# Attention on one core: score evictions ahead of masks and lower halves on VectorE, and W1 split at the end of attention

## What was changed

In tiles 2 to 31, VectorE evicts two chunks, makes lower half 2 of the tile before, evicts one, makes lower half 3 and the inverse of the sum, evicts one, normalises, evicts one, masks block 0, and evicts the rest; masks 1 to 3, the shift and lower halves 0 and 1 follow. ScalarE makes exponentials 2 and 3 ahead of upper halves 2 and 3. SyncE's queue takes the x1 store first, then transposes 2 and 3 of the tile before. W1 is loaded, reduced, scaled and split during the last context product instead of in setup; W2 is split at the end of setup.

```diff
--- before.py
+++ after.py
@@ -91,7 +91,6 @@
             return ctx.enter_context(nc.semaphore(name))
 
         q_scr = nc.dram_tensor("q_scr", (NT, P, 2 * DB * P), F16, kind="Internal").ap()
-        w1_scr = nc.dram_tensor("w1_scr", (P, DB * 2 * D), F16, kind="Internal").ap()
         h2_scr = nc.dram_tensor("h2_scr", (NT, P, 2 * DB * P), F16, kind="Internal").ap()
         x1_scr = nc.dram_tensor("x1_scr", (N, D), F32, kind="Internal").ap()
 
@@ -122,7 +121,7 @@
         bkb = view(KR, 48, 2, F32).rearrange("p (a n) -> p a n", a=DB)
         bvb = view(KR, 50, 2, F32).rearrange("p (a n) -> p a n", a=DB)
         bm_b = view(KR, 52, 2, F32)
-        w232, w1_s = wview(KR, 54), wview(KR, 24)
+        w232 = wview(KR, 54)
 
         key32 = view(VR, 0, 64, F32).rearrange("p (t d) -> p t d", d=D)
         xg = [rows32(R, 8 * n) for n in range(2)]
@@ -134,7 +133,7 @@
         u_b = view(R, 44, 2, F32)
         junk = [view(R, kb, 1, BF16) for kb in (46, 47, 72, 73)]
         value_scan = rows32(R, 48)
-        w2hl, w1hl = [view(r, kb, 8, F16).rearrange("p (a h d) -> p a h d", a=DB, h=2) for r, kb in ((R, 56), (KR, 8))]
+        w2hl = view(R, 56, 8, F16).rearrange("p (a h d) -> p a h d", a=DB, h=2)
 
 
         value_homes = [rows32(r, kb) for r, kb in ((R, 48), (R, 24), (VR, 48), (VR, 56))]
@@ -153,6 +152,7 @@
         sizes = view(R, 68, 4, F32)
 
 
+        w1_s = wview(R, 0)
         w1p = view(R, 32, 8, F16).rearrange("p (a h d) -> p a h d", a=DB, h=2)
         h2g = [view(r, kb, 8, F16).rearrange("p (s h a n) -> p s h a n", s=GT, h=2, a=DB)
                for r, kb in ((R, 16), (R, 24), (VR, 0), (VR, 8), (VR, 16), (VR, 24), (VR, 0), (VR, 8))]
@@ -211,8 +211,8 @@
         weight_product, weight_evacuated = sem("weight_product"), sem("weight_evacuated")
         maxima_made, maxima_shared, dve_own, scales_made = sem("maxima_made"), sem("maxima_shared"), sem("dve_own"), sem("scales_made")
         weight_hi, weight_lo, rs_made = sem("weight_hi"), sem("weight_lo"), sem("rs_made")
-        w1_stored, weights_scanned, weight_scales, dve_weights = [sem(n) for n in (
-            "w1_stored", "weights_scanned", "weight_scales", "dve_weights")]
+        w2_scanned, w2_scaled, w1_scanned, w1_scaled, w1_hi, w1_lo, dve_weights = [sem(n) for n in (
+            "w2_scanned", "w2_scaled", "w1_scanned", "w1_scaled", "w1_hi", "w1_lo", "dve_weights")]
 
         x_loaded = [sem(f"x_loaded{b}") for b in range(2)]
         key_loaded = [sem(f"key_loaded{b}") for b in range(2)]
@@ -243,7 +243,7 @@
         x_in, xb_made, x1_made, x1_stored, dve_norm = [sem(s) for s in ("x_in", "xb_made", "x1_made", "x1_stored", "dve_norm")]
         var4_made, std4_made, xn4_made, h2_hi, h2_lo, h2_turned, h2_stored = [sem(s) for s in (
             "var4_made", "std4_made", "xn4_made", "h2_hi", "h2_lo", "h2_turned", "h2_stored")]
-        w1_back, b1_in = sem("w1_back"), sem("b1_in")
+        b1_in = sem("b1_in")
         h2_back = [sem(f"h2_back{g}") for g in range(NG)]
         support_full, support_hi, support_lo = sem("support_full"), sem("support_hi"), sem("support_lo")
 
@@ -360,9 +360,6 @@
                              qst[k % 2].rearrange("p s h a n -> p s (h a n)")).then_inc(q_stored[k % 2], 16)
             for k in range(NG):
                 group_loads(k)
-                if k == 1:
-                    sp.wait_ge(weight_product, 2 * DB + 2)
-                    sp.dma_start(w1_s, w1.rearrange("(a p) d -> p a d", p=P)).then_inc(w1_in, 16)
                 if k >= 3:
                     store_queries(k - 3)
 
@@ -384,9 +381,6 @@
             def split_done(g):
                 sp.wait_ge(split_hi, g + 1)
                 sp.wait_ge(split_lo, g + 1)
-            sp.wait_ge(weight_hi, 3)
-            sp.wait_ge(weight_lo, 3)
-            sp.dma_start(w1_scr, w1hl.rearrange("p a h d -> p (a h d)")).then_inc(w1_stored, 16)
             store_queries(NG - 3)
             sp.wait_ge(value_scanned, NG)
             load_values(0)
@@ -474,32 +468,34 @@
             turn_probs(0, 2)
             turn_probs(0, 3)
             attention_loads(2)
-            for m in range(HC):
-                turn_probs(1, m)
-            attention_loads(3)
+            turn_probs(1, 0)
+            turn_probs(1, 1)
             for t in range(2, NT):
                 store_x1(t - 2)
+                turn_probs(t - 1, 2)
+                turn_probs(t - 1, 3)
+                if t + 1 < NT:
+                    attention_loads(t + 1)
+                else:
+                    sp.dma_start(w1_s, w1.rearrange("(a p) d -> p a d", p=P)).then_inc(w1_in, 16)
                 load_x(t - 1)
                 turn_h2(t - 2)
                 turn_probs(t, 0)
                 store_h2(t - 2)
-                for m in range(1, HC):
-                    turn_probs(t, m)
-                if t + 2 < NT:
-                    attention_loads(t + 2)
+                turn_probs(t, 1)
 
 
             store_x1(NT - 2)
+            turn_probs(NT - 1, 2)
+            turn_probs(NT - 1, 3)
+            load_h2(0)
+            load_h2(1)
             load_x(NT - 1)
             turn_h2(NT - 2)
+            store_h2(NT - 2)
+            sp.wait_ge(w1_hi, 1)
+            sp.wait_ge(w1_lo, 1)
             sp.dma_start(tt[0], adj[rows(0), :]).then_inc(adj5_in[0], 16)
-            for b in range(2):
-                sp.wait_ge(p_turned[b], turned_count(NT - 1, HC - 2 + b))
-            sp.wait_ge(w1_stored, 16)
-            sp.dma_start(w1p.rearrange("p a h d -> p (a h d)"), w1_scr).then_inc(w1_back, 16)
-            load_h2(0)
-            load_h2(1)
-            store_h2(NT - 2)
             sp.wait_ge(context_quarter, HC * NT)
             for g in range(2, 6):
                 load_h2(g)
@@ -569,21 +565,24 @@
                     pool.tensor_tensor(qst[k % 2][:, :, 1, o, :], q32[:, o % 2, :].rearrange("p (s n) -> p s n", s=GT),
                                        qst[k % 2][:, :, 0, o, :], ALU.subtract).then_inc(q_lo, 1)
             lower_queries(0)
-            pool.wait_ge(weights_scanned, 2)
-            pool.partition_all_reduce(gmx[:, 4:6], mx[:, 4:6], P, RMAX).then_inc(maxima_shared, 1)
-            for k in range(1, NG - 1):
+            pool.wait_ge(w2_scanned, 1)
+            pool.partition_all_reduce(gmx[:, 4:5], mx[:, 4:5], P, RMAX).then_inc(maxima_shared, 1)
+            for k in range(1, NG):
+                if k == NG - 3:
+                    pool.wait_ge(maxima_made, 2)
+                    pool.partition_all_reduce(gmx[:, 2:4], mx[:, 2:4], P, RMAX).then_inc(maxima_shared, 1)
                 lower_queries(k)
-            pool.wait_ge(maxima_made, 2)
-            pool.partition_all_reduce(gmx[:, 2:4], mx[:, 2:4], P, RMAX).then_inc(maxima_shared, 1)
-            lower_queries(NG - 1)
 
 
             def add_bias(t):
                 pool.wait_ge(x_in, 16 * t + 16)
                 pool.tensor_tensor(X, X, b2_b[:], ALU.add).then_inc(xb_made, 1)
             add_bias(0)
-            with pool.Fori(1, NT) as t:
+            with pool.Fori(1, NT - 1) as t:
                 add_bias(t)
+            pool.wait_ge(w1_scanned, 1)
+            pool.partition_all_reduce(gmx[:, 5:6], mx[:, 5:6], P, RMAX).then_inc(maxima_shared, 1)
+            add_bias(NT - 1)
 
 
             def add_conv_bias(j, b):
@@ -804,7 +803,8 @@
                                              start=(n == 0), stop=(n == 3 * DB - 1))
                             n += 1
                     last.then_inc(support_full, 1)
-            pe.wait_ge(w1_back, 16)
+            pe.wait_ge(w1_hi, 1)
+            pe.wait_ge(w1_lo, 1)
             pe.wait_ge(scores_scaled, CH * NT)
             support(0)
             pe.wait_ge(x1_made, NT)
@@ -936,10 +936,9 @@
                 if k >= 2:
                     query(k - 2, 2)
                     query(k - 2, 3)
-                if k == 3:
-                    act.wait_ge(weight_scales, 1)
-                    for w, g, staged in ((w232, G_W2, w2hl), (w1_s, G_W1, w1hl)):
-                        act.activation(staged[:, :, 0, :], w, ACT.Copy, scale=col(g)).then_inc(weight_hi, 1)
+                if k == NG - 1:
+                    act.wait_ge(w2_scaled, 1)
+                    act.activation(w2hl[:, :, 0, :], w232, ACT.Copy, scale=col(G_W2)).then_inc(weight_hi, 1)
 
 
             def upper_keys(tiles):
@@ -960,7 +959,7 @@
             query(NG - 1, 0)
             query(NG - 1, 1)
             act.wait_ge(scales_made, 2)
-            act.wait_ge(w1_stored, 16)
+            act.wait_ge(weight_lo, 2)
             act.wait_ge(q_product, DB * (NG - 1))
             upper_keys(range(GT))
             query(NG - 1, 2)
@@ -1043,8 +1042,15 @@
                             magnitudes(n)
                         for n in range(HC):
                             exponentials(n)
-                            upper_parts(idx(s), tt[s[1]], n)
+                            if n < 2:
+                                upper_parts(idx(s), tt[s[1]], n)
```

(63 more changed lines are left out.)

## What the kernel has to compute

```python
h = relu(layernorm(x))
q = h @ Wq.T + bq;  k = key @ Wk.T + bk;  v = value @ Wv.T + bv
s = (q @ k.T) / sqrt(4096) * adj
s = where(abs(s) < 1e-5, -1e9, s)
x = x + (softmax(s) @ v) @ Wm.T + bm
h = relu(layernorm(x))
x = x + adj @ (h @ W1) + b1
```

## Where the time went without the edit

| what | value |
|---|---|
| time, median of 3 runs | 2224.44 us (2222.01 to 2225.31) |
| the profiled execution, its own time | 2223.36 us |
| its span in the profile | 2221.6 us |
| TensorE busy | 2118.7 us, 95% of the span |
| VectorE busy | 1309.9 us, 59% |
| ScalarE busy | 722.9 us, 33% |
| one attention step (first exponential of a tile to that of the next, 1006.45 to 1049.65) | 43.2 us |
| VectorE busy in 43 us of the middle of attention (1006 to 1049) | 27.16 us |

### Profiler output for the unedited kernel

One profiled execution on the slowest core, in us unless ns is written; L12 is line 12 of the kernel. 1 busy time (PEld: TensorE's weight loads), 2 busy tenths in 40 slices (PEclk: granted clock), 3 DMA queues, 4 the chain that ended last, 5 costly groups with the idle time before them and its releaser, 6 DMA issues.

```text
span 2221.6 us, 25150 instructions
## 1 busy us (share of the span) xinstructions
PE 2118.7 (95%) x9736; PEld 970.7 (44%) x9736; DVE 1309.9 (59%) x1738; ACT 722.9 (33%) x922; POOL 244.4 (11%) x106
## 2 busy tenths in 40 slices
PE   8797899999999999999999999999999999999999
PEld 4444444444444444444444444444444444444444
DVE  4785556656666665666666566656663455555552
ACT  4785343343343334334333433443341200000000
POOL 0241000000000000000000000000000013333331
PEclk9899899999999999999999999999999999999999
DMA  6766447455436445643644464455447599999992
GB/s 217 261 231 176 125 103 175 109 123 156 118 101 144 142 109 123 157 117 101 144 142 109 120 157 116 102 137 151 109 82 259 161 263 267 265 264 264 265 266 64
DMA packets 532300, 360.82 MB, mean 162 GB/s; under 512 B 471840, under 2 KB 471840, under 8 KB 523808
## 3 DMA queue, kind: packets, MB, share of 16 engines
q1 hardware_dynamic: 532256, 360.24, 59.3%
HBM read 208.15 MB, written 34.60 MB: 109 GB/s over the span
## 4 chain that ended last, share of the span: by engine, by line
PE 35%; DMA 23%; DVE 19%; ACT 11%; issue 7%; SPq 5%; POOL 0%; DVEq 0%; ACTq 0%; POOLq 0%
PE ps L826 20%; DMA x_scr<-work_region 11%; DMA work_region<-work_region 10%; DVE work_region L1248 5%; ACT work_region L979 4%; PE ps L803 4%; PE ps L732 4%; ACT work_region L986 3%; DVE work_region L1246 3%; DVE work_region L1280 3%; SPq L442 3%; PE ps L752 2%; DVE rmax L1250 2%; PE ps L741 2%; DVE work_region L1254 2%
## 5 line engine op out<-in xcount | busy, mean ns | idle before, releaser
L752 PE MATMUL ps<-key_region,work_region 128*128 128x512 f16 x3072 | 678.3, 380 | 45.9 <-DVE work_region L1280 45.8
L741 PE MATMUL ps<-value_region,work_region 128*128 128x512 f16 x3072 | 668.3, 379 | 1.9 <-DMA work_region<-work_region 1.9
L752 PEld LDWEIGHTS ps<-key_region,work_region 128*128 128x128 f16 x3072 | 297.8, 98 | 417.4 <-DVE work_region L1280 65.3
L741 PEld LDWEIGHTS ps<-value_region,work_region 128*128 128x128 f16 x3072 | 300.5, 98 | 365.2 <-issue 3.2
L826 PE MATMUL ps<-key_region,value_region 128*128 128x512 f16 x2048 | 442.2, 379 | 0.0
L1254 DVE TENSOR_TENSOR work_region<-work_region 128x1024 f16<-128x1024 f32 x128 | 157.8, 1234 | 280.0 <-ACT work_region L998 280.0
L826 PEld LDWEIGHTS ps<-key_region,value_region 128*128 128x128 bf16 x2048 | 200.4, 98 | 241.6
L979 ACT ACTIVATE work_region<-work_region 128x1024 f32<-128x1024 f32 x128 | 135.2, 1056 | 337.0 <-DVE work_region L1280 336.2
L583 POOL TENSOR_TENSOR work_region<-work_region,b_b 128x512 f32<-128x512 f32 x32 | 66.8, 2088 | 1424.0 <-DMA work_region<-in_x_dram 1424.0
L1280 DVE SCALAR_TENSOR_TENSOR work_region<-ps,r_s,work_region 128x512 f32<-128x512 f32 x256 | 180.5, 744 | 17.3 <-DVE linv L1263 13.7
L986 ACT ACTIVATE work_region<-work_region,nbias,sc 128x1024 f32<-128x1024 f32 x128 | 158.4, 1238 | 90.4 <-DVE nbias L1274 90.4
(11 more groups left out here) (126 smaller groups left out, 1113.0 us busy)
## 6 DMA issues: line engine op xcount, KB each, us to landing
work_region<-in_adj_dram SPq DMA_DIRECT2D x64, 2048.0 KB, 8.4
work_region<-in_L_gnn_value_dram SPq DMA_DIRECT2D x12, 1024.0 KB, 7.5
work_region<-in_x_dram SPq DMA_DIRECT2D x8, 1024.0 KB, 6.9
value_region<-in_L_gnn_key_dram SPq DMA_DIRECT2D x8, 1024.0 KB, 9.4
q_scr<-work_region SPq DMA_DIRECT2D x8, 1024.0 KB, 5.1
work_region<-q_scr SPq DMA_DIRECT2D x32, 256.0 KB, 8.1
work_region<-in_x_dram SPq DMA_DIRECT2D x32, 256.0 KB, 2.8
x_scr<-work_region SPq DMA_DIRECT2D x32, 256.0 KB, 8.4
```

The costliest lines, as they stand in the source:

```text
L741: last = pe.matmul(bank(6 + b), pT[m][:, lh * (SC // P) + k, :], VV[:, (SC // P) * m + k, rh, :], start=(m == 0 and k == 0 and i == 0), st ...
L752: last = pe.matmul(bank(n % 4), qT[s[1]][:, lh, a, :], KT[:, rh, a, n * D:(n + 1) * D], start=(i == 0), stop=(i == 3 * DB - 1))
```

## Timing with the edit

The kernel now needs 2.9% less time.

The kernel after takes 2157.5 us (median of 4 runs, 2154.02 to 2160.83) against 2223.23 us for the kernel before in the same runs; the ratio is 0.9705, with a 95% interval of 0.9685 to 0.9726. That is 65.7 us faster; 49 us were forecast (2224 to 2175), and the time lies 5.5 us under the range. The profiled execution spans 2157.0 us, 64.6 us less than before.

What follows compares the result with a forecast made beforehand. The prediction took TensorE to bound the kernel, held up in attention by VectorE's evictions. Its terms, 43 (attention) + 4 (end) + 2 (setup) = 49 us, took 2224 to 2175 us, range 2163 to 2191 us.

Steps and rivals of the forecast that it cites:

- the step that failed: Whole kernel: TensorE bounds it, busy for 95% of the span, held up in attention by VectorE's evictions almost alone.
- the wait for the x1 store: Attention: the normalisation waited 2.73 us for this store, evictions came late, and TensorE stood 1.44 us for a score bank.
- the normalisation behind four evictions: Attention, VectorE's queue: with this move and the earlier x1 store issue, the store should have landed before the normalisation.
- VectorE's work in the score half: Attention: evictions, two lower halves, one mask block, normalisation and small operations take about 13 us of some 21 us.
- Three masks behind the scores: Attention: three of four mask blocks go under the context products, leaving one of 3.25 us between evictions.
- the recorded wait of 1.44 us: Attention: TensorE's wait for a score bank; nearly all such waits go in 30 changed tiles, 43 us gained.
- few more from smoother streaming: Attention: perhaps a few us gained beyond the 43 us; not included in the sum.
- The wait of 4.6 us for the stored h2: End of attention: goes because those loads move up, and the clock of 0.92 recovers; 4 us in the sum.
- The W1 chain: Last context products: reducing, scaling and splitting W1 takes 15 to 20 us against 20 us cover, giving back up to 3 us.
- Setup: 2 us forecast: Setup: loses a load, a store and some VectorE and ScalarE work, against a late W2 split; 2 us gained.
- The strongest way to the other side: Attention: lower halves 2 and 3 some 9 us late cost 2 us a tile, about 2240 us; slower given 0.05.

## Looking back

### Why the prediction was right about the direction and wrong about the bound and the size

**The main cause.** Most of the 65.7 us came because the store of x1 is issued ahead of the 2 MB adjacency load (and the small query load that follows it) instead of behind them, so that it lands in 2.3 us instead of 8.4 us (3.2 us with that move alone). With that one move in the kernel before, and VectorE's list untouched, the kernel took 2171.6 us instead of 2222.6 us, and attention 1284.8 us, as in the full change (1284.6 us, against 1338.2 us before). That is 51.0 us of the 65.7 us; moving the split of W1 and the loads at the end gave about 8 us, and the remaining 6.5 us are not put down to one part. With the early store alone undone in the changed kernel it took 2221.6 us (ratio 0.9996, 0.9984 to 1.0008): everything is lost, the W1 part's gain too. The new order on VectorE, for which the change is named, gained nothing measurable: without the early store attention took 1349.4 us (9.7 us of it one wait at the last context product), and beside the early store it takes no more off attention. It only gave VectorE more to spare: its evictions waited 186.6 us for score products, against 48.6 us with the early store alone.

**What bounds the kernel: the step that failed.** The prediction said that TensorE bounds the kernel, since it is busy for 95% of the span, that one wait of VectorE holds it up in attention, and that the gain is the sum of TensorE's recorded waits. In the kernel before it was a loop through VectorE, ScalarE and the DMA queue that set the tile's 43.2 us: VectorE waited for a score chunk 3.6 us in the whole run, four times in 256, while after the change it waits 186.6 us. The loop runs from the evictions over the masks, the exponentials, the lower halves and their transposes, x1, its store and the normalisation to the next evictions. An engine that bounds is waited for; the engine that TensorE waits for in nearly every tile, and that hardly ever waits for TensorE, is on the loop that sets the pace. The chain of work that ended last, on the page before, had it too: 35% TensorE, and of that only 4% score and context products, against 53% for DMA, VectorE and ScalarE together. Without the store's wait the loop is shorter than the 41.44 us that TensorE's products need, and TensorE does bound. The Trainium skill, in Perfetto Trace Analysis (Identifying the Most-Contended Engine), takes occupancy as the sign of the bottleneck among VectorE, ScalarE and GpSimd. In this trace VectorE was busy 27.16 of 43 us in attention, 63%, far from full, and yet it was on the loop that set the time; the waits, not the busy share, showed it.

**Which part helps.** The prediction named the wait for the x1 store as the cause, and that was right. It gave the cure to two moves, the normalisation behind four evictions and the store ahead of the load. The first does next to nothing by itself: with the normalisation behind eviction 3 in the kernel before, the kernel took 2219.6 us (ratio 0.9987, 0.9977 to 0.9997), because the wait of 2.1 us stayed in the loop and made the first eviction of the next tile late instead of the fourth of this one. VectorE's work in the score half was estimated at 13 of 21 us, and 14.1 of 20.7 us were measured in one tile of the changed kernel; but room in one half says nothing of a loop that is itself too long.

**The masks.** Three masks behind the scores were to make room. With them put back between the evictions of the changed kernel it took 2160.6 us, and attention the same 1284.6 us.

**The size in attention: the term that was too small.** The forecast was 30 times the recorded wait of 1.44 us, 43 us, and it put nothing into the sum for the "few more from smoother streaming" that it mentioned; the traces show 53.6 us. Of the 16.7 us by which the whole sum fell short, 10.6 us are here, 2.9 us at the end, 1.7 us in setup and 1.5 us in none of the three stretches. All recorded waits together are 45.8 us, already 2.8 us more. The rest is what the rows do not call a wait. A product lasts 379 ns, but the next follows after 216 ns (41.44 us for 192); a recorded wait starts at the end of the last product, so each of the 31 stalls cost 0.16 us more, 5 us in all. And 12 products after a stall of 2.09 us took 4.27 us at a mean clock of 0.63 of 2.4 GHz (so most of that stretch at the 1.2 GHz level), where others took 2.76 us. The sum is 45.8 + 5.0 + 1.5 = 52.3 us, near 53.6 us. It would have been read better from the floor of a tile: the products of one take 41.44 us, the tile took 43.2 us, and 30 x 1.76 is 53 us.

**The end: 4 us forecast, 6.9 us measured.** The wait of 4.6 us for the stored h2 went as forecast, though not only because its loads moved up: with these loads and W1 left as before it was already down to 2.4 us. With it the granted clock recovered: before, the first 96 support products took 23.21 us at a mean clock of 0.90 of 2.4 GHz (part of the stretch at the 1.2 GHz level) behind that wait of 4.6 us; after, they took 20.88 us at 1.00. The 4.6 us and these 2.3 us are the whole 6.9 us. The W1 chain, for which up to 3 us had been taken off, gave nothing back: it ran from 1612.00 to 1621.95 us, 10 us where 15 to 20 us were estimated, and TensorE wanted it at 1627.16 us. With W1 left in setup, and the loads at the end as before, the changed kernel took 2165.7 us, so the W1 part as a whole is worth 8.2 us.

**Setup: 2 us forecast, 3.7 us between the two profiles.** One execution with the old setup differs from another by as much: four profiles gave 346.2 to 351.7 us, three with the new setup 339.8 to 344.9 us. So something is gained, but the number is not settled by these runs, nor which part of the setup gives it. One thing goes with the new setup in all seven profiles: TensorE's wait for ScalarE ahead of the transposes of x is 14.8 to 16.1 us with the old one and 8.2 to 8.6 us with the new one. It was not tested alone.

**The strongest way to the other side.** Lower halves 2 and 3 were to hold evictions up if the transposes came late. With the early store TensorE waited for no eviction, and VectorE waited for score products 182 times. It was a fair fear with the wrong trigger: with the store late in the changed kernel TensorE waited 40.2 us for evictions.

### What to carry to other kernels

Where TensorE waits a little in every tile, ask first whether the engine that it waits for ever waits for TensorE; if not, look for a loop through that engine that sets the pace. In this kernel the gain came from taking a wait out of that loop, not from moving it to another place in it. A small store that something waits for should go out ahead of a large load on the same queue: here that move alone gave 51 of 65.7 us. Size the gain from the floor of the tile (products times their spacing) rather than from the sum of the recorded waits.

### What was not expected of the hardware

VectorE and GpSimd slowed each other down. GpSimd's bias add (128x512) had a median of 2.20 us before and 1.27 us after; before, one began at 1041.42 us, 0.1 us behind a wide mask add of VectorE, and took 2.25 us. In the kernel after, that mask add (L1249), 1.22 us in the median, took 2.17 us where the two met, and the one-input step ahead of it (L1247), 0.80 us in the median, took 1.82 us at another meeting:

```profile
1006.80 1.55 POOL L579 TENSOR_TENSOR work_region<-work_region,b_b 128x512 f32<-128x512 f32 x1 [40.67 <-DMA work_region<-in_x_dram]
1007.27 2.17 DVE L1249 TENSOR_TENSOR work_region<-work_region 128x1024 f32<-128x1024 f32 x1
...
1047.87 1.82 DVE L1247 TENSOR_SCALAR work_region<-work_region,sc 128x1024 f32<-128x1024 f32 x1
1047.87 1.27 POOL L579 TENSOR_TENSOR work_region<-work_region,b_b 128x512 f32<-128x512 f32 x1 [39.51 <-DMA work_region<-in_x_dram]
```

So the new order moved the cost of the meeting from GpSimd to VectorE, where it now falls into slack. The Trainium skill, in the GPSIMD Engine Reference (Specifications), says that GpSimd shares its SBUF interfaces with VectorE and contends with VectorE instructions of two SBUF inputs. The mask add has two, and the trace agrees, with 0.95 us lost.
